# Checks of the weights' low bits in six pieces, an earlier branch, and the second batch's sums of q behind it, in an attention and FFN kernel

### What is the reference?

```python
def second_taylor_expansion(x):               # q and k, per head of 16
    x2 = jnp.einsum('...i,...j->...ij', x, x) * 0.5 ** 0.5
    return jnp.concatenate([x0, x, x2.reshape(...)], axis=-1)     # x0: ones

# attention
normed = rms_norm(x, gamma)
q, k, v = ...                                 # normed @ w_q, normed @ w_kv, 8 heads
q = second_taylor_expansion(q * dh ** (-0.5))
k = second_taylor_expansion(k)
kv_state = jnp.einsum('bhnd,bhne->bhde', k, v)
den = jnp.einsum('bhnd,bhd->bhn', q, jnp.sum(k, axis=2))
out = jnp.einsum('bhnd,bhde->bhne', q, kv_state) / jnp.maximum(den, EPS)
attn = out @ w_out

# FFN; _tlin(x, w, s) is einsum('bsi,oi->bso', x, w) * s
h = jax.nn.silu(_tlin(x, w1_w, w1_s)) * _tlin(x, w2_w, w2_s)
h = jax.nn.gelu(_tlin(h, h1_w, h1_s), approximate=False)
h = jax.nn.gelu(_tlin(h, h2_w, h2_s), approximate=False)
ffn = _tlin(h, w3_w, w3_s)

x = _layernorm(x + attn)                      # x1 in the kernel
x = _layernorm(x + ffn(x))
```

### What was edited?

It acts on the fill alone, steps 0 to 2.

- The low-bit checks of the weights become six instead of three: five of 1024 columns and one of 512 (before: 2048, 2048 and 1536). One stands at ScalarE's start, two at the end of step 0, two where the first check stood and one where the second stood. The third check's place is empty.
- The first load of weights is divided in two semaphores, and rounding follows that division.
- TensorE adds the sums of the checks right behind the output projection. VectorE reduces them right behind the mean and variance of x1, ahead of the scaling of x1 and of the low part of q.
- The sums of q of batch 1 (0, 1, the first rest and 2), which stood ahead of the branch, now stand behind it, between the products of the first FFN layer; ScalarE's squares follow them there.
- GpSimd computes the inverse deviation of x1 ahead of the second half of its small k products, and these wait for the scaled x1. VectorE's feature products 1 to 3 of k follow the low part of x1.

```diff
--- before.py
+++ after.py
@@ -121,8 +121,12 @@
         oh1 = o3 + KT * D
         oh2 = oh1 + KT * HID
         WN = oh2 + KT * HID
-        LOADS = (3, 1, 1)
-        w_parts = ((0, oh1), (oh1, oh2), (oh2, WN))
+        LOADS = (2, 1, 1, 1)
+        w_parts = ((0, o3), (o3, oh1), (oh1, oh2), (oh2, WN))
+
+        half = KT * HID // 2
+        CHECKS = ((0, o3, 0), (o3, oh1, 1), (oh1, oh1 + half, 2), (oh1 + half, oh2, 2), (oh2, oh2 + half, 3),
+                  (oh2 + half, WN, 3))
         w_hi = sb("w_hi", [P, WN], F32R)
         w_raw = sb("w_raw", [P, WN])
 
@@ -172,19 +176,19 @@
         zrstd = sb("zrstd", [P, NT])
 
         table_use = sb("table_use", [P, 1])
-        lo_sums = sb("lo_sums", [P, 3])
+        lo_sums = sb("lo_sums", [P, len(CHECKS)])
         lo_sum = sb("lo_sum", [1, 1])
 
 
         consts_loaded, scales_loaded, sel_loaded = sem("consts_loaded"), sem("scales_loaded"), sem("sel_loaded")
         sel_ready = sem("sel_ready")
         qkv_w_loaded, w_out_loaded = sem("qkv_w_loaded"), sem("w_out_loaded")
-        ffn_w_loaded = [sem(f"ffn_w_loaded{n}") for n in range(3)]
+        ffn_w_loaded = [sem(f"ffn_w_loaded{n}") for n in range(4)]
         x_loaded = [sem(f"x_loaded{p}") for p in range(2)]
         stored = sem("stored")
         consts_set = sem("consts_set")
         qkv_w_ready = sem("qkv_w_ready")
-        w_hi_ready = [sem(f"w_hi_ready{part}") for part in range(3)]
+        w_hi_ready = [sem(f"w_hi_ready{part}") for part in range(4)]
         lo_sums_ready, lo_sums_added, lo_sum_ready = (sem(n) for n in ("lo_sums_ready", "lo_sums_added", "lo_sum_ready"))
         sq_ready, ss_ready, ssc_ready, rn_ready, xn_ready = (
             sem(n) for n in ("sq_ready", "ss_ready", "ssc_ready", "rn_ready", "xn_ready"))
@@ -274,11 +278,12 @@
                     sp.dma_start(out_d[bass.ds(t - 3, 1)].rearrange("b p j d -> (b p) j d"), o_b[:, :, :])\
                         .then_inc(stored, 16)
 
-            load_ffn_weights(0, (o1, w1t), (o2, w2t), (o3, w3t))
+            load_ffn_weights(0, (o1, w1t), (o2, w2t))
+            load_ffn_weights(1, (o3, w3t))
             sp.dma_start(sel_raw[:, :], sel_d).then_inc(sel_loaded, 16)
             peeled(step, 0)
-            load_ffn_weights(1, (oh1, h1t))
-            load_ffn_weights(2, (oh2, h2t))
+            load_ffn_weights(2, (oh1, h1t))
+            load_ffn_weights(3, (oh2, h2t))
             sp.dma_start(w_o[:, :], w_out).then_inc(w_out_loaded, 16)
             peeled(step, 1)
             steps_from_2(sp, step)
@@ -471,16 +476,20 @@
             def steps_with(in_full):
                 def step(t, par, front, middle, ffn, tail):
                     if is_step(t, 2):
-                        for part in range(3):
+                        for part in range(4):
                             pe.wait_ge(w_hi_ready[part], 1)
+                        transpose_x1(1, 0)
+                        sums_of_q(1, 0)
                     if ffn:
                         layer1(t, 0, in_full)
                     if is_step(t, 2):
-                        sums_of_q(1, 3)
-                        sums_of_q(1, 4)
+                        sums_of_q(1, 1)
+                        rest_of_q(1, 0)
                     if ffn:
                         layer1(t, 1, in_full)
                     if is_step(t, 2):
+                        for f in (2, 3, 4):
+                            sums_of_q(1, f)
                         rest_of_q(1, 1)
                         sums_of_q(1, 5)
                         sums_of_q(1, 6)
@@ -587,23 +596,17 @@
                 project_q(1)
                 pe.wait_ge(w_out_loaded, 16)
                 project_out(1)
-                sums_of_q(1, 0)
-                sums_of_q(1, 1)
-                rest_of_q(1, 0)
-                pe.wait_ge(lo_sums_ready, 3)
-                nc.tensor.matmul(fps[0:1, 3, 0:3], half_c, lo_sums[:, :], start=True, stop=True)\
+                pe.wait_ge(lo_sums_ready, len(CHECKS))
+                nc.tensor.matmul(fps[0:1, 3, 0:len(CHECKS)], half_c, lo_sums[:, :], start=True, stop=True)\
                     .then_inc(lo_sums_added, 1)
-                sums_of_q(1, 2)
 
             peeled(steps_with(False), 0)
             second_step()
             pe.wait_ge(lo_sum_ready, 1)
             lo_bits = pe.value_load(lo_sum[:, :].bitcast(mybir.dt.int32))
             with pe.If(lo_bits != 0):
-                transpose_x1(1, 0)
                 steps_from_2(pe, steps_with(True))
             with pe.Else():
-                transpose_x1(1, 0)
                 steps_from_2(pe, steps_with(False))
 
 
@@ -657,15 +660,15 @@
                 act.wait_ge(f_full, written(FPS, t, "x1T"))
                 nc.scalar.activation(x1T[0][:, :], fps[:, bank_of(FPS, "x1T"), :], ACT.Copy).then_inc(x1hi_ready, 1)
 
-            def weights_low_bits(part, done):
-
+            def weights_low_bits(n):
+
+                a, b, part = CHECKS[n]
                 act.wait_ge(ffn_w_loaded[part], 16 * LOADS[part])
-                if done:
-                    act.wait_ge(lo_sums_ready, done)
-                a, b = w_parts[part]
+                if n > 0:
+                    act.wait_ge(lo_sums_ready, n)
                 unused = hid[1][1][:, :, :].rearrange("p k n -> p (k n)")
                 low = w_raw[:, a:b].bitcast(mybir.dt.uint16).rearrange("p (n two) -> p n two", two=2)[:, :, 0]
-                nc.scalar.activation(unused[:, 0:b - a], low, ACT.Copy, accum_out=lo_sums[:, part:part + 1])\
+                nc.scalar.activation(unused[:, 0:b - a], low, ACT.Copy, accum_out=lo_sums[:, n:n + 1])\
                     .then_inc(lo_sums_ready, 1)
 
             def state_copy(t):
@@ -706,9 +709,12 @@
 
             def step(t, par, front, middle, ffn, tail):
                 if is_step(t, 2):
+                    square_sums(1, 0)
                     silu(t, 0)
-                    square_sums(1, 3, 4)
+                    square_sums(1, 1)
+                    square_rest(1, 0)
                     silu(t, 1)
+                    square_sums(1, 2, 3, 4)
                     square_rest(1, 1)
                     square_sums(1, 5, 6)
                 if middle:
@@ -730,7 +736,8 @@
                     act.wait_ge(sel_loaded, 16)
                     nc.scalar.activation(sel[:, :], sel_raw[:, :], ACT.Copy).then_inc(sel_ready, 1)
                 if is_step(t, 1):
-                    weights_low_bits(1, 0)
+                    weights_low_bits(3)
+                    weights_low_bits(4)
                 if ffn:
                     gate_hi(t, 0)
                     silu(t, 2)
@@ -750,22 +757,20 @@
                 if front:
                     copy_kv(t, 3)
                 if is_step(t, 1):
-                    weights_low_bits(2, 1)
+                    weights_low_bits(5)
                 if ffn:
                     gelu(t, 0, 0)
                     gelu(t, 0, 1)
                 if front and not is_step(t, 0):
                     copy_q(t)
-                if is_step(t, 1):
-                    weights_low_bits(0, 2)
                 if ffn:
                     gelu(t, 0, 2)
                     gelu(t, 0, 3)
-                if front:
+                if front and not is_step(t, 1):
                     square_sums(t, 0, 1)
                 if ffn:
                     gelu(t, 1, 0)
-                if front:
+                if front and not is_step(t, 1):
                     square_rest(t, 0)
                     square_sums(t, 2)
                 if is_step(t, 1):
@@ -787,6 +792,9 @@
                 if front and not is_step(t, 1):
                     square_rest(t, 1)
                     square_sums(t, 5)
+                if is_step(t, 0):
+                    weights_low_bits(1)
+                    weights_low_bits(2)
                 if front and not is_step(t, 0) and not is_step(t, 1):
                     square_sums(t, 6)
                 if middle:
@@ -797,6 +805,7 @@
             act.wait_ge(consts_set, 1)
             load_table(ACT.Square, v_one[:, 0, 0, 0:1])
             square(0, 0)
+            weights_low_bits(0)
             act.wait_ge(consts_loaded, 16)
             peeled(step, 0)
             peeled(step, 1)
@@ -1005,17 +1014,19 @@
 
                 round_weights(dve, nc.vector, 0)
                 round_weights(dve, nc.vector, 1)
+                round_weights(dve, nc.vector, 2)
                 x_lo(1)
-                round_weights(dve, nc.vector, 2)
+                round_weights(dve, nc.vector, 3)
                 normalise(1)
                 phi_k_main(1, 0)
                 sum_x1(1, 0)
+                dve.wait_ge(lo_sums_added, 1)
+                nc.vector.tensor_reduce(lo_sum[:, :], fps[0:1, 3, 0:len(CHECKS)], AX.X, ALU.add)\
+                    .then_inc(lo_sum_ready, 1)
+                norm_scale(0, x1p, mv, rstd, mv_ready, rstd_ready, x1[0], x1_ready)
                 q_lo(1)
-                norm_scale(0, x1p, mv, rstd, mv_ready, rstd_ready, x1[0], x1_ready)
```

(7 more changed lines are left out.)

### What does the profiler show before the change?

One profiled execution on the slowest core, in us unless ns is written; L12 is line 12 of the kernel. 1 busy time (PEld: TensorE's weight loads), 2 busy tenths in 40 slices (PEclk: granted clock), 3 DMA queues, 4 the chain that ended last, 5 costly groups with the idle time before them and its releaser, 6 DMA issues.

```text
span 567.0 us, 11454 instructions
## 1 busy us (share of the span) xinstructions
PE 541.8 (96%) x3598; PEld 408.8 (72%) x3598; DVE 457.4 (81%) x981; ACT 460.6 (81%) x952; POOL 159.1 (28%) x246
## 2 busy tenths in 40 slices
PE   7839999999999999999999999999999999999994
PEld 4426787778688786868878686877878687786772
DVE  4865769878797987879798787979888787968764
ACT  4757798897979888897988889797988979787773
POOL 3541323133142322315141231514223141400000
PEclk9977999999999999999999999999999999999997
DMA  8000000000000000000000000000000000000000
GB/s 285 5 22 1 5 17 1 20 20 20 21 13 24 0 18 18 18 18 18 18 0 18 18 18 18 18 18 0 18 18 18 18 18 18 1 18 1 20 1 37
DMA packets 7366, 12.25 MB, mean 22 GB/s; under 512 B 816, under 2 KB 1840, under 8 KB 7344
## 3 DMA queue, kind: packets, MB, share of 16 engines
q1 hardware_dynamic: 7056, 11.86, 6.4%
q10 hardware_dynamic: 288, 0.10, 0.1%
HBM read 7.77 MB, written 4.19 MB: 21 GB/s over the span
## 4 chain that ended last, share of the span: by engine, by line
PE 88%; issue 4%; DVE 2%; ACT 1%; POOLq 0%; POOL 0%; DVEq 0%
PE fps L422 27%; PE fps L425 27%; PE ring L359 6%; PE ring L389 5%; PE ring L339 5%; PE ring L313 4%; PE ring L398 3%; PE ring L406 3%; PE ring L320 2%; PE fps L467 1%; PE fps L414 1%; PE ring L346 1%; PE ring L300 1%; PE ring L369 1%; DVE h L910 1%
## 5 line engine op out<-in xcount | busy, mean ns | idle before, releaser
L422 PE MATMUL fps<-hid_hi,w_hi 128*128 128x512 f32 x576 | 229.6, 399 | 0.0
L425 PE MATMUL fps<-hid_lo,w_hi 128*128 128x512 f32 x576 | 227.1, 394 | 1.3 <-DVE hid_lo L924 0.9
L697 ACT ACTIVATE hid_hi<-fps,col 128x512 fp32r<-128x512 f32 x128 | 90.2, 705 | 54.5 <-PE fps L425 54.5
L425 PEld LDWEIGHTS fps<-hid_lo,w_hi 128*128 128x128 f32 x576 | 108.3, 188 | 25.7 <-DVE hid_lo L924 2.5
L422 PEld LDWEIGHTS fps<-hid_hi,w_hi 128*128 128x128 f32 x576 | 108.4, 188 | 25.0 <-issue 3.4
L924 DVE TENSOR_TENSOR hid_lo<-fps,hid_hi 128x512 fp32r<-128x512 f32 x128 | 88.1, 689 | 31.5 <-ACT fps L699 30.1
L699 ACT ACTIVATE fps<-fps,col 128x512 f32<-128x512 f32 x128 | 86.5, 675 | 0.0
L648 ACT ACTIVATE phiT<-ring 128x512 f32<-128x512 f32 x127 | 77.1, 637 | 3.7 <-PE ring L339 2.6
L910 DVE SCALAR_TENSOR_TENSOR h<-fps,col,gate_zo 128x512 f32<-128x512 f32 x64 | 47.8, 748 | 39.4 <-ACT gate_zo L684 33.8
L249 DVE TENSOR_TENSOR phi_k<-phi_k 128x896 f32<-128x896 f32 x64 | 69.2, 1085 | 1.4 <-ACT v_one L621 1.3
L339 PE MATMUL ring<-qT,sel 128*128 128x512 f32 x128 | 53.1, 420 | 6.2 <-DVE qT L833 3.6
(11 more groups left out here) (99 smaller groups left out, 899.2 us busy)
## 6 DMA issues: line engine op xcount, KB each, us to landing
x_b<-in_x SPq DMA_DIRECT2D x16, 256.0 KB, 2.7
out<-gate_zo SPq DMA_DIRECT2D x16, 256.0 KB, 2.0
w_raw<-in_h SPq DMA_DIRECT2D x2, 1024.0 KB, 9.0
w_raw<-in_w SPq DMA_DIRECT2D x3, 256.0 KB, 4.1
sel_raw<-in_sel SPq DMA_DIRECT2D x1, 320.0 KB, 5.3
w_qkv_raw<-in_w_kv SPq DMA_DIRECT2D x1, 128.0 KB, 2.8
const<-in_consts ACTq DMA_DIRECT2D x1, 92.0 KB, 3.1
w_qkv_raw<-in_w_q SPq DMA_DIRECT2D x1, 64.0 KB, 3.6
```

The costliest lines, as they stand in the source:

```text
L422: nc.tensor.matmul(fps[:, bank, :], w[:, o:o + P], hi, start=start, stop=False)
L425: return nc.tensor.matmul(fps[:, bank, :], w[:, o:o + P], lo, start=False, stop=stop)
L697: nc.scalar.activation(hid[1 - layer][0][:, m, :], fps[:, bank, :], ACT.Gelu, scale=scale)\
```

### What were the times without the change?

| | before |
|---|---|
| median of 3 runs | 569.73 us (567.96 to 570.62) |
| the profiled execution | 568.82 us, span 567.0 us |
| TensorE busy | 541.8 us, 96% of the span |
| VectorE, ScalarE, GpSimd busy | 457.4, 460.6, 159.1 us |
| TensorE's share of the chain that ended last | 88% |
| TensorE's mean granted clock | 0.983 of full |

### What was expected?

TensorE was taken to bound nearly the whole kernel except the fill, where a chain over four engines leads to x1 and the branch. Terms -2.6 + 0.7 + 1.7 - 0.4 - 0.9, about -1.5 us, gave 568.2 us, range 565.8 to 570.2.

### Faster or slower?

About level: a run takes 0.40% less time than it did.

| | before | after |
|---|---|---|
| median | 570.1 us (13 runs) | 566.82 us (13 runs, 566.13 to 568.58) |
| ratio to the kernel before | | 0.9960, 95% interval 0.9947 to 0.9973 |
| span of the profiled execution | 567.0 us | 565.0 us |
| output projection starts | 30.11 us | 30.30 us |
| reduction of the checks starts | 36.69 us | 33.63 us |

The kernel is faster by 0.4%: 2.3 us by the ratio, 2.0 us by the two traces. The medians lie 3.3 us apart because the runs of either kernel fall into two groups, a faster and a slower one: before, 5 runs near 568.4 us and 8 near 570.4, after, 10 near 566.8 and 3 near 568.3, which is a gain of 1.6 us in the faster group and of 2.1 in the slower. The whole of the 2.0 us of the traces is there when the second state is copied. Both kernels do the same work behind that point.

A forecast was written before the change was run, and what follows sets the result against it.

The forecast's parts named there:

- The branch is what binds, not x1: Fill, ahead of the transposes of x1: branch comes near 39.0 us, scaled x1 at about 37, still in time.
- The reduction comes 2.6 us sooner, less 0.7 for the checks ahead of the first state's copy, 1.9 in all: Fill: reduction follows the variance, 2.6 us earlier; two checks delay the chain about 0.7; branch 1.9 us earlier.
- Four products behind the branch cost 1.7 us, of which 0.4 fill a wait and 0.9 come back by an earlier clock: 0.4 us in all: Behind the branch: four q products add 1.7 us at low clock, less 0.4 and 0.9 for the clock risen sooner.
- The gain stays to the end: From state on: work as before and TensorE full, so the gain of about 1.5 us stays to the end.
- On the other side, a clock low for longer and a slower branch, 573 us: Fill: clock low some 4 us longer while the branch's 3.97 us grow, giving 573 us; slower at all 0.08.

### Why was the prediction right in its time and wrong in three of its terms?

The kernel took 566.8 us, 0.4% less than before by the ratio of the runs (0.9947 to 0.9973), where I had forecast 568.2 us and a gain of 1.5 us. The traces give a gain of 2.0 us. Part of that nearness is luck: the branch gained 1.0 us more than forecast and the work behind it lost 0.5 us more, and the two misses have opposite signs.

**The main cause of the gain is that VectorE reduces the sums of the checks ahead of x1's scaling, right behind the variance.** TensorE has to add the sums early for it, and does so right behind the output projection (31.36 us instead of 35.97). That reduction releases TensorE's branch, and nothing behind the branch starts until some 4.2 us after it, whatever else is ready. It started at 33.63 us instead of 36.69, the transposes of x1 at 37.99 instead of 40.86. With only the reduction put back behind the scaling (2.3 us later), the kernel lost the whole gain: its ratio to the kernel before was 1.0005 (0.9990 to 1.0020), and the state's matmuls came 2.65 us later than in the changed kernel, counted from the output projection.

How the earlier release turns into time is less clear, as TensorE's clock goes with it. Counted from the output projection, the granted clock rose after 14.8 to 15.5 us in the five kernels whose ratio lies below 1, and after 18.3 to 18.9 us in the three without a gain (the kernel before, that with the reduction put back, and that with TensorE filled before). From 45.8 to 49.0 us the changed kernel's TensorE worked without a pause at the upper level, 2.4 GHz, where the kernel before still had the lower, 1.2 GHz. So the 2.0 us are work that started sooner and a clock that rose sooner, and no run moved one of them alone; one that came near it stands below.

Point by point:

- *The branch is what binds, not x1.* Right. x1 was scaled by 36.03 us, and the transposes that read it started at 37.99. A nearly fixed time lies between reduction and transposes: from the end of the one to the start of the other 4.02 us before, 4.22 after, 4.2 to 4.6 in the other kernels where the reduction released it. The Trainium skill ("Runtime: NRT & Kernel Launch", "Instruction fetch mechanics") says that a taken branch with its target outside the fetched pages forces a fetch of the target before execution goes on. The trace of the kernel before fits this without showing it: three of the four packets that its DMA engines moved from 34 to 44 us were instructions, one of them between 38 and 39 us, while TensorE had nothing to run until 40.86; for which engine they came it doesn't tell.
- *The reduction comes 2.6 us sooner, less 0.7 for the checks ahead of the first state's copy, 1.9 in all.* Both terms missed to the same side. The reduction came 3.06 us sooner and the transposes 2.87. I had left the addition behind the variance at its 0.72 us; it took 0.17 us, as GpSimd no longer ran a product of k beside it. With GpSimd's order put back it took 0.71 us, and the reduction ran 0.62 us later. And the two checks delayed the copy by 0.42 us, not 0.7: the distance from the state's matmuls to the copy is 2.77 us with them and 2.35 us without. I had added durations of the rows; ScalarE's next operation starts while the one before it is still being counted, so that both checks with their reads took 2.02 us from 20.09 to 22.11, and the first started at 20.09 where I had reckoned with 20.4.
- *Four products behind the branch cost 1.7 us, of which 0.4 fill a wait and 0.9 come back by an earlier clock: 0.4 us in all.* Wrong in size: 0.86 us. From transposes to state's matmuls it took 9.29 us instead of 8.43. The wait for the split of x1 did fall from 1.61 to 1.08 us. But the clock gave little, counted from the transposes: it rose 7.8 us after them, where it had risen 8.2 us after them. Of the 1.7 us, 0.5 for the wait and the 0.86 that remained leave some 0.3 for the clock, by estimate, instead of 0.9. Its low stretch was 10.2 us instead of 13.6, but what was cut lay ahead of the transposes (2.5 us of it instead of 5.5), where TensorE stood idle or, for 1.5 us, was busy with the four products that have moved. With the kernel before filled with products in TensorE's first idle place, the low stretch was 10.2 us as well, and the ratio 1.0005: no gain. In the changed kernel such a filling took the low stretch to 6.8 us and brought 0.3 us in the trace, 0.9958 against 0.9960 in the ratio.
- *The gain stays to the end.* Right: 2.01 us at the state's copy, 2.0 us in the span.
- *On the other side, a clock low for longer and a slower branch, 573 us.* Not so, though TensorE ran nothing but the tiny adding between 31.4 and 38 us: the low stretch was shorter, and from reduction to transposes it took only 0.2 us longer.

What the other parts of the change are worth is small, and not told apart from nothing by the ratios. With the four products of q put back ahead of the branch, and ScalarE's, VectorE's and GpSimd's orders with them (the reduction stays early), the ratio was 0.9972 (0.9959 to 0.9986); with three checks in the old places 0.9977 (0.9959 to 0.9994); with GpSimd's order alone put back 0.9976 (0.9960 to 0.9992). Each interval overlaps that of the changed kernel and lies below 1. So, by the middle values, none of them is needed for more than about half of the gain. The first was a surprise: I had said that the products, waiting for the low part of q, would hold the branch until 37 us. The transposes came at 39.92, 4.16 us after that low part was ready and only 3.4 us after the last product began. What held the branch was the last wait ahead of it, not the products' own running; that the sequencer goes ahead of queued products fits this, but was not tried by itself.

In that kernel the stretch behind the branch took only 7.07 us, with the clock up 5.4 us after the transposes: they came only 0.94 us sooner than before, the clock rose 3.7 us sooner, and the state's matmuls came 2.3 us sooner. Behind the branch it has the products and the orders of the kernel before, so the 1.4 us by which that stretch was shorter are most likely the clock's, more than the branch's 0.94. Left open: how the changed kernel's 2.0 us divide between the earlier start and the earlier clock, and what a clock high throughout would bring.

### What carries over to other kernels?

A decision that an engine waits for deserves the first place behind its inputs: here an operation of 0.15 us stood behind 2.6 us of VectorE's other work (34.10 to 36.69) that could wait, and the branch's own 4.2 us came on top, so that even data ready 2 us before the transposes waited. Look for the last semaphore ahead of a branch as well as for the last product. Of a lower clock count the part in which the engine has work: cutting 3.4 us of it mostly ahead of that work brought nothing here. When a term is read from a row, ask whether its duration was the operation's own or a neighbour's.

### What did the runs show of the hardware?

**A small VectorE operation lasted as long as GpSimd's product beside it.** The addition on 128x4 elements was under way from 33.36 to 34.08 us before, and GpSimd's product from 33.30 to 34.04 (timeline of the kernel before, GpSimd):

```profile
33.30 0.74 POOL L1081 TENSOR_TENSOR phi_k<-phi_k,k_mid 128x256 f32<-128x256 f32 x1
34.15 1.01 POOL L1095 TENSOR_TENSOR rstd<-veps,const 128x4 f32<-128x4 f32 x1
```

It ended when the product did. With no GpSimd product beside it, it took 0.17 us, in all four kernels that have GpSimd's new order; in the four with the old one it took 0.71 to 0.74. The reduction, a read of PSUM, took 0.14 or 0.15 us in all. The Trainium skill ("SBUF — State Buffer", "Who interferes with whom") describes a pair of ports that VectorE and GpSimd share as an exclusive lock, held for a whole instruction, for which `tensor_scalar` in a two-port mode can contend. The 0.55 us that the addition took longer agree with it.

**The clock can also fall earlier in the fill, and there it costs.** In four of the eight traces it was low as well somewhere between 15 and 23 us, and in three of these the 64 state matmuls of batch 0 took longer. From the timeline of the kernel with the reduction moved behind the scaling (start us, us):

```profile
19.30 3.87 PE L364 MATMUL ring<-phi_k,v_one 128*32 128x153 f32 x64
```

From that of the kernel after:

```profile
19.25 2.29 PE L364 MATMUL ring<-phi_k,v_one 128*32 128x153 f32 x64
```

Most of these 1.6 us reached the chain to x1: the output projection started at 31.54 us instead of 30.30, 1.2 us later. The kernel after had a low stretch too, but it was over before the state's matmuls. TensorE alone by stretches (us, busy, granted clock, DMA), with the reduction moved:

```profile
13.00:15.00 2.00, 0.15 (x1) 1.00 0.65 230
15.00:17.00 2.00, 2.00 (x6) 0.69 0.00 0
17.00:19.00 2.00, 1.79 (x4) 0.50 0.00 0
19.00:21.00 2.00, 2.00 (x29) 0.50 0.00 0
```

The same stretches of the kernel after:

```profile
13.00:15.00 2.00, 0.11 (x1) 1.00 0.76 272
15.00:17.00 2.00, 2.00 (x5) 0.51 0.00 0
17.00:19.00 2.00, 1.79 (x5) 0.63 0.00 0
19.00:21.00 2.00, 2.00 (x57) 1.00 0.03 8
```

Both fell after 13 to 15 us, in which TensorE was all but idle. So it was in the kernel before, busy for 0.22 us of that stretch, and there its clock did not fall.
